# A Perceiver block on one core: one ScalarE copy and one group of VectorE operations change places in the order by hand

## The chip, the cores and the metric

The kernel runs on one core of a Trainium2 chip. The metric is the device time of one execution in microseconds (us): 1168.32 for the kernel before, the median of three runs (1166.94 to 1169.43). TensorE is the matrix engine, VectorE (DVE in the rows), ScalarE (ACT) and GpSimd (POOL) work on elements, and SyncE (SP) issues most DMAs. Each engine runs its own list of instructions in order, and the lists meet only in semaphores.

## The reference

x is (128, 32, 256), the context (128, 257, 256): 128 batches with 32 queries each. Three residual stages follow each other.

```python
x = x + xattn(layernorm(x), ctx, ctx)   # 16 heads of 16, softmax, no scaling of the scores
x = x + attn(layernorm(x))              # rms norm for q and k, rotary, sigmoid weights
x = x + ffn(layernorm(x))               # 8 experts, top 1, 160 places each, gelu
...
logits = tokens @ gate_w + gate_b
probs = softmax(logits); expert_idx = argmax(probs)
mask1 = one_hot(expert_idx, 8)
pos = sum(cumsum(mask1, axis=0) * mask1, axis=-1) - 1      # place in the expert's list
```

The sigmoid weights are divided by their sum. A token whose place is 160 or more is left out of the expert stage.

## The kernel before

The 4096 rows of x are 32 tiles of 128 rows, four batches each. A loop over bodies i = 0 to 33 works on three tiles at once: the cross attention of tile i (`xa`), the first half of the self-attention of tile i - 1 (`s1`, `t1`), and its second half with the routing of tile i - 2 (`s2`, `t2`); `q` marks bodies that prepare the queries and the context of tile i + 1. The choice of the expert lies one body later still (`t2 - 1`, from body 3). After the loop come the eight experts.

Each body has four quarters, j = 0 to 3, one for each batch of the tile. In each quarter TensorE runs `scores` (L423), keys of the next batch (L393), values of the next batch (L403), `transpose_probs` (L439) and `weighted_values` (the gather, L452), with short pieces of the other tiles in between (the dictionary `between`). The order on every engine is written out by hand. TensorE's order around the change is

- j = 0: scores, scores2 (L499, after the DMAs that lay `qkT` out block by block in `qbd2`), keys, values, transpose_probs, project_out of `att` (L461), gather
- j = 1: scores, transpose_queries (L375), keys, self_values (L514), values, more self_values, transposes, positions (L530, L531), transpose_probs, self_values, gather
- j = 3: scores, transpose of q and k (L491), keys, project_queries (L382), values, transpose of the routed rows into `y2t_ps` (L467), transpose_probs, gate (L522, reads `y2T`), project_v2 (L484), gather

VectorE runs in each quarter `maxima` (L929), `normalise` (L936, L940) and, but for j = 2, the copy `probsT` of the first half of the transposed probabilities out of PSUM (L946); the gather waits for it and for ScalarE's copy of the other half (L755). `norm_x_apply` (L910) makes `xn` for transpose_queries, and SP loads the next `xq` (L251) when it is done. `choose` is six small operations, each waiting for the one before it (L1071 to L1083): gate probabilities, their maximum, and the one-hot row `oh` of the expert. `residual1` (L972) reads what project_out left in PSUM and starts the chain to `y1`.

ScalarE runs in each quarter `exps` (L721), `keys` (L730), `values` (L746, the copy `vv` of the values of the next batch), `probsT` (L755) and the rounding of the context `context_hi` (L739). In j = 3 `queries` (L711) and the copy of `y2T` (`copy_rows`, L698) stand between keys and values.

Where a tile in PSUM has several readers in turn, TensorE waits for the last reader. Two such waits touch the change, in `scores`, at j = 0 for the values of the self-attention that were read out of `spare`, and in `weighted_values`:

```python
if j == 0 and t >= 2:
    pe.wait_ge(s["v2_done"], t - 1)
...
pe.wait_ge(s["ptb_evac" if c else "pta_evac"], b + 1)
```

Of the kernel before, what the change touches and what calls it, by code (L numbers as in the profile page):

```python
# [85 lines left out]
def build(nc, a, out):  # L86
    ctx = ExitStack()
    with ctx:
# [56 lines left out]
        y2T = sb("y2T", [P, C, P])  # L145
# [38 lines left out]
        spare2_c = score[:, 3, 0:C * P].rearrange("p (c n) -> p c n", c=C)  # L184
# [47 lines left out]
        def once(t, n=0):  # L232

            return t == n
# [448 lines left out]
        def _(act):  # L683
# [12 lines left out]
            def copy_rows(dst, src, ready, t, done):  # L696
                act.wait_ge(s[ready], t + 1)
                af(dst, src, ACT.Copy).then_inc(s[done], 1)  # L698
# [58 lines left out]
            def rows_hi(t):  # L757
                act.wait_ge(s["y1t_ps"], t + 1)
                act.wait_ge(s["v2_ps"], t)
                af(y1T_p[:, HI], spare_c, ACT.Copy).then_inc(s["y1T_hi"], 1)  # L760
# [43 lines left out]
            def body(i, half):  # L804
                q, xa, s1, s2 = stages(i)
                t1, t2 = i - 1, i - 2
                for j in range(TB):
                    ahead = xa and (j < TB - 1 or q)
                    ta, ja = (i, j + 1) if j < TB - 1 else (i + 1, 0)
                    if j == 3 and once(i):  # L810
                        act.wait_ge(s["scaled"], 2 * C)
                        weight_hi(aqk_p[:, HI, 0], aqk[:, 0, :])
                        weight_hi(aqk_p[:, HI, 1], aqk[:, 1, :])
                        weight_hi(av_p[:, HI], av[:, :, :])
                    if xa and (j < 2 or q):
                        context_hi(*((i, j + 2) if j < 2 else (i + 1, j - 2)))
                    if j == 0 and i >= 3:
                        gate_exp(t2 - 1)
                    if j == 1 and q:
                        copy_rows(xnT[:, :, :], sh_c, "qt_ps", i + 1, "xnT_done")  # L820
                    if j == 3 and s1:

                        act.wait_ge(s["qbd2_in"], 16 * HH * t1)
                        copy_rows(qkT[:, :, :].rearrange("p c n -> p (c n)"), shared[:, :], "qkt_ps", t1, "qkT_done")
                    if xa:
                        exps(i, j)
                    if ahead:
                        keys(ta, ja)
                    if j == 0 and s2:
                        sigmoid_tanh(t2)  # L830
                    if j == 2 and s2:
                        act.wait_ge(s["o2_ps"], t2)
                        copy_rows(att2[:, :, :], spare_c, "at2_ps", t2, "att2_done")
                    if j == 1 and s1:
                        squares(t1)
                    if j == 3 and q:
                        queries(i + 1, 1 - half)
                    if j == 3 and s2:
                        copy_rows(y2T[:, :, :], spare2_c, "y2t_ps", t2, "y2T_done")
                    if ahead:  # L840
                        values(ta, ja)
                    if j == 1 and s1:
                        rows_hi(t1)
                    if j == 0 and s2:
                        sigmoid_abs(t2)
                    if xa:
                        probsT(i, j)
                    if j == 0 and s2:
                        sigmoid_exp(t2)
# [26 lines left out]
        def _(dve):  # L876
# [55 lines left out]
            def normalise(t, j):  # L932
                b = TB * t + j
                for c in range(C):
                    dve.wait_ge(s["exp_done"], 2 * b + c + 1)
                    v.reciprocal(rsum[:, 2 * c:2 * c + 2], esum[:, 2 * c:2 * c + 2]).then_inc(s["rsum_done"], 1)  # L936
                    dve.wait_ge(s["rsum_done"], 2 * b + c + 1)
                    for g in range(2):
                        m = 2 * c + g
                        last = v.tensor_scalar(prob[:, m, 0:SM], prob[:, m, 0:SM], rsum[:, m:m + 1], None, ALU.mult)  # L940
                    last.then_inc(s["norm_done"], 1)

            def probsT(t, j):
                b = TB * t + j
                dve.wait_ge(s["pt_done"], 2 * b + 1)
                v.tensor_copy(probT[:, 0, :, :].rearrange("p n x -> p (n x)"), score[:, 0, :]).then_inc(s["pta_evac"], 1)  # L946
# [121 lines left out]
            def choose(t):  # L1068

                dve.wait_ge(s["ex_done"], t + 1)  # L1070
                v.reciprocal(rse[:, :], se[:, :]).then_inc(s["route_step"], 1)  # L1071
                dve.wait_ge(s["route_step"], 5 * t + 2)
                v.tensor_scalar(pr[:, :], ex[:, :], rse[:, 0:1], None, ALU.mult).then_inc(s["route_step"], 1)
                dve.wait_ge(s["route_step"], 5 * t + 3)
                v.tensor_reduce(row[:, 2 * D:2 * D + 1], pr[:, :], AX.X, ALU.max).then_inc(s["route_step"], 1)
                dve.wait_ge(s["route_step"], 5 * t + 4)
                v.scalar_tensor_tensor(eqr[:, :], pr[:, :], row[:, 2 * D:2 * D + 1], k["rank"], ALU.is_equal, ALU.mult
                                       ).then_inc(s["route_step"], 1)
                dve.wait_ge(s["route_step"], 5 * t + 5)
                dve.wait_ge(s["slot_done"], t)  # L1080
                v.tensor_reduce(top[:, :], eqr[:, :], AX.X, ALU.max).then_inc(s["top_done"], 1)
                dve.wait_ge(s["top_done"], t + 1)
                v.tensor_scalar(oh[:, :], eqr[:, :], top[:, 0:1], None, ALU.is_equal).then_inc(s["oh_done"], 1)  # L1083
# [35 lines left out]
            def body(i, half):  # L1119
                q, xa, s1, s2 = stages(i)  # L1120
                t1, t2 = i - 1, i - 2
                if xa:
                    maxima(i, 0)
                    context_lo(i, 2)
                if s1:
                    extract(t1)
                if once(i):
                    norm_x(1)
                if xa:
                    normalise(i, 0)  # L1130
                if q:
                    norm_x_apply(i + 1)
                if xa:
                    probsT(i, 0)
                if i >= 3:
                    choose(t2 - 1)
                if s1:
                    residual1(t1)
                if s1:
                    residual1_stats(t1)  # L1140
                    residual1_mean(t1)
                if once(i):
                    last_values()
                if s2:
                    sigmoid_product(t2)

                if xa:
                    maxima(i, 1)
                if s1:
                    norm1(t1)  # L1150
                if xa:
                    context_lo(i, 3)
                if xa:
                    normalise(i, 1)
                if xa:
                    probsT(i, 1)
                if i >= 3:
                    position(t2 - 1)
                if s1:
                    rows_lo(t1)  # L1160
                if s2:
                    inverse2(t2)
                    weigh2(t2)

                if xa:
                    maxima(i, 2)
                if s1:
                    evac_qk(t1)
                if xa:
                    normalise(i, 2)  # L1170
                if s1:
                    rope_products(t1)
                if q:
                    context_lo(i + 1, 0)
                if s1:
                    rope_add(t1)
                if once(i):
                    setup_scales()

                if s2:  # L1180
                    residual2(t2)
                if xa:
                    maxima(i, 3)
                if s2:
                    residual2_stats(t2)
                    residual2_mean(t2)
                if q:
                    context_lo(i + 1, 1)
                if s2:
                    norm2(t2)  # L1190
                if xa:
                    normalise(i, 3)
                    probsT(i, 3)
                if norms_ahead(i):
                    norm_x(i + 2)
                if s2:
                    logits(t2)
                if s1:
                    evac_v2(t1)
                if once(i):  # L1200
                    setup_parts()
# [174 lines left out]
```

## Time and profile before

| | |
|---|---|
| median of three runs | 1168.32 us |
| the profiled execution | 1169.43 us, span 1167.2 us |
| TensorE busy | 1089.2 us, 93% |
| TensorE weight loads | 921.2 us, 79% |
| VectorE busy | 890.8 us, 76% |
| ScalarE busy | 810.0 us, 69% |
| GpSimd busy | 252.8 us, 22% |
| mean granted TensorE clock | 0.973 |

The span is the part of the execution that the trace covers. Shares are means over the span, stages with different limits included: the loop over tiles ends at about 1070 us, and the experts follow. The end of a matmul is modelled, so two matmuls that follow closely overlap in the rows, and the time from start to start is the better measure of what one takes. The same holds for short operations of VectorE and ScalarE.

### The profile page before, as it was taken

To read this page: it belongs to the slowest core of one execution; us is meant where nothing else is said; L and a number is where in the kernel's file an instruction comes from. 1 tells how busy PE (TensorE), PEld (TensorE's weight loads), DVE (VectorE), ACT (ScalarE), POOL (GpSimd) and SP (SyncE) were. 2 spreads that over 40 slices of the span, in tenths; PEclk is the share of its full clock that TensorE was granted. 3 is DMA by queue.
4 is the path that set the end of the run, shared out by engine and by line. 5 is a ranking of instruction groups with operands and counts; after the bars stand their busy time and mean duration, and the time that the engine had idled before them with its cause. 6 is when DMAs were issued, how large, how long until landed. Compare 5 with 4: busy or idle time off the path is not lost. (4 is left out here: it accounts for less than half of the span.)

```text
span 1167.2 us, 42401 instructions
## 1 busy us (share of the span) xinstructions
PE 1089.2 (93%) x16905; PEld 921.2 (79%) x16905; DVE 890.8 (76%) x2654; ACT 810.0 (69%) x2441; POOL 252.8 (22%) x565
## 2 busy tenths in 40 slices
PE   6899999999999999999999999999999999853996
PEld 5678788888888888888888888877888888732996
DVE  5778888888888888888888888888888888841111
ACT  5677777778777787777787777877777777620221
POOL 0001221222222222222222222222122222222111
PEclk9899999999999999999999999999999999975998
DMA  5443411222212211112211111112111111001573
GB/s 136 120 113 95 169 48 59 64 64 60 61 57 59 61 59 42 54 57 55 57 42 53 55 56 58 56 57 58 39 57 54 53 57 35 16 10 36 179 255 104
DMA packets 71922, 82.26 MB, mean 70 GB/s; under 512 B 16987, under 2 KB 50732, under 8 KB 71728
## 3 DMA queue, kind: packets, MB, share of 16 engines
q1 hardware_dynamic: 65280, 75.19, 21.8%
q0 software_dynamic: 3200, 3.71, 0.9%
q8 instruction: 135, 2.21, 0.8%
q10 hardware_dynamic: 3248, 0.66, 0.3%
q14 instruction: 59, 0.48, 0.1%
HBM read 64.79 MB, written 16.56 MB: 70 GB/s over the span
## 5 line engine op out<-in xcount | busy, mean ns | idle before, releaser
L721 ACT ACTIVATE prob<-score,nmx 128x257 f32<-128x257 f32 x512 | 236.1, 476 | 121.0 <-DVE nmx L929 120.9
L393 PE MATMUL kps<-ctx_p,wk_p 128*128 128x256 f32 x1536 | 215.5, 290 | 0.6 <-issue 0.6
L929 DVE TENSOR_REDUCE nmx<-score 128x2 f32<-128x514 f32 x256 | 165.3, 687 | 64.3 <-PE score L423 64.3
L403 PE MATMUL vps<-wv_p,ctx_p 128*128 128x256 f32 x1536 | 213.9, 289 | 0.0
L393 PEld LDWEIGHTS kps<-ctx_p,wk_p 128*128 128x128 f32 x1536 | 196.1, 192 | 18.7 <-issue 13.9
L403 PEld LDWEIGHTS vps<-wv_p,ctx_p 128*128 128x128 f32 x1536 | 193.4, 192 | 0.9
L940 DVE TENSOR_SCALAR prob<-prob,rsum 128x256 f32<-128x256 f32 x512 | 159.6, 355 | 9.2
L1255 POOL TENSOR_TENSOR rstd<-ve,const 128x1 f32<-128x1 f32 x64 | 53.0, 829 | 481.1 <-DVE ve L983 271.3
L439 PE MATMUL score<-const,prob 128*128 128x128 f32 x1024 | 147.7, 279 | 5.3 <-DVE prob L940 3.7
L439 PEld LDWEIGHTS score<-const,prob 128*128 128x128 f32 x1024 | 112.6, 141 | 20.4 <-DVE prob L940 18.3
L730 ACT ACTIVATE kT<-kps,b_k 128x256 f32<-128x256 f32 x256 | 108.7, 484 | 28.1 <-PE kps L393 26.8
L739 ACT ACTIVATE ctx_p<-ctxT,nlast 128x256 fp32r<-128x256 f32 x256 | 119.6, 536 | 2.3 <-DMA ctxT<-in_ctxT 1.4
L921 DVE SCALAR_TENSOR_TENSOR ctx_p<-ctxT,nlast,ctx_p 128x256 fp32r<-128x256 f32 x256 | 111.8, 478 | 6.2 <-ACT ctx_p L739 6.2
L721 ACT ACTIVATION_READ_ACCUMULATOR prob<-score,nmx 128x1 f32 x512 | 105.0, 205 | 0.0
L452 PEld LDWEIGHTS gather<-probT,vv 128*32 128x32 f32 x4096 | 71.0, 109 | 30.1 <-issue 22.1
L452 PE MATMUL gather<-probT,vv 128*32 128x64 f32 x4096 | 92.4, 225 | 2.2 <-DVE probT L946 0.7
L746 ACT ACTIVATE vv<-vps 128x512 f32<-128x512 f32 x128 | 80.2, 627 | 18.4 <-PE vps L403 18.4
L423 PE MATMUL score<-kT,qz 32*64 32x257 f32 x2048 | 88.9, 402 | 0.4 <-issue 0.3
L946 DVE COPY probT<-score 128x512 f32<-128x512 f32 x96 | 66.3, 691 | 26.6 <-PE score L439 23.8
L755 ACT ACTIVATE probT<-score 128x512 f32<-128x512 f32 x128 | 80.0, 625 | 7.5 <-PE score L439 6.0
L867 ACT ACTIVATE hid<-score,ffb 128x160 f32<-128x160 f32 x64 | 20.9, 392 | 67.1 <-PE score L653 66.2
L514 PEld LDWEIGHTS shared<-v2a,th 32*32 32x32 f32 x4096 | 44.4, 108 | 21.8 <-issue 11.2
(150 smaller groups left out, 1747.7 us busy)
## 6 DMA issues: line engine op xcount, KB each, us to landing
ctxT<-in_ctxT SPq DMA_DIRECT2D x128, 257.0 KB, 3.0
w<-in_w SPq DMA_DIRECT2D x16, 1024.0 KB, 8.5
xq<-in_x SPq DMA_DIRECT2D x32, 128.0 KB, 2.0
xr<-in_x SPq DMA_DIRECT2D x32, 128.0 KB, 2.1
qbd<-qkT SPq DMA_DIRECT2D x256, 16.0 KB, 1.8
out<-row SPq DMA_DIRECT2D x32, 128.0 KB, 2.0
slots<-row SPq DMA_DIRECT2D x10, 257.0 KB, 5.4
x_a<-slots SPq DMA_DIRECT2D x8, 129.0 KB, 2.1
```

Of the source, the lines that this page charges most:

```text
L393: last = mm(kps[:, c, :], wk_p[:, x, n, c * P:(c + 1) * P], ctx_p[:, g, y, n, :], start=(n, x) == (0, LO), stop=(n, y) == (C - 1, LO))
L403: last = mm(vps[:, c, :], ctx_p[:, g, x, n, c * P:(c + 1) * P], wv_p[:, y, n, :], start=(n, x) == (0, LO), stop=(n, y) == (C - 1, LO))
L423: last = mm(score[64 * e:64 * e + 64, m, 0:S], qz[rows, half, e, j, :, :].rearrange("p h q -> p (h q)"), kT[rows, b_slot(j), e, :], start= ...
L439: last = nc.tensor.transpose(score[:, 2 * c, at:at + P], prob[:, 2 * c + g, n * P:(n + 1) * P], k["ident"])
L452: last = mm(gather[32 * g:32 * g + 32, c, :, j * L:(j + 1) * L], vv[:, b_slot(j), n, c * P + 32 * g:c * P + 32 * g + 32], probT[:, c, n, 2 ...
L721: last = af(prob[:, m, :], score[:, m, 0:S], ACT.Exp, bias=nmx[:, m:m + 1], scale=1.0, accum_out=esum[:, m:m + 1])
L730: last = af(kT[:, j % 2, c, 0:SM], kps[:, c, :], ACT.Identity, bias=b_k[:, c:c + 1], scale=1.0)
L739: last = af(ctx_p[:, g, HI, c, :], ctxT[:, r, c, g, 0:SM], ACT.Identity, bias=nlast[:, c, b:b + 1], scale=1.0)
L746: af(vv[:, j % 2], vps[:, :, :], ACT.Copy).then_inc(s["v_evac"], 1)
L921: last = v.scalar_tensor_tensor(ctx_p[:, g, LO, c, :], ctxT[:, r, c, g, 0:SM], nlast[:, c, b:b + 1], ctx_p[:, g, HI, c, :].bitcast(F32), A ...
L929: v.tensor_reduce(nmx[:, 2 * c:2 * c + 2], score[:, 2 * c:2 * c + 2, 0:S], AX.X, ALU.max, negate=True).then_inc(s["max_done"], 1)
L940: last = v.tensor_scalar(prob[:, m, 0:SM], prob[:, m, 0:SM], rsum[:, m:m + 1], None, ALU.mult)
```

## The change

On ScalarE, in quarter j = 3, the copy of `y2T` moves behind the copy of the values `vv` (and behind `rows_hi`, which runs at j = 1 only). On VectorE, in quarter j = 0, `choose` moves from behind `probsT` to ahead of it, and `norm_x_apply` from ahead of `probsT` to behind it. No operation, wait or buffer is added or removed.

```diff
@@ ScalarE, body
                     if j == 3 and q:
                         queries(i + 1, 1 - half)
-                    if j == 3 and s2:
-                        copy_rows(y2T[:, :, :], spare2_c, "y2t_ps", t2, "y2T_done")
                     if ahead:
                         values(ta, ja)
                     if j == 1 and s1:
                         rows_hi(t1)
+                    if j == 3 and s2:
+                        copy_rows(y2T[:, :, :], spare2_c, "y2t_ps", t2, "y2T_done")
@@ VectorE, body
                 if xa:
                     normalise(i, 0)
+                if i >= 3:
+                    choose(t2 - 1)
+                if xa:
+                    probsT(i, 0)
                 if q:
                     norm_x_apply(i + 1)
-                if xa:
-                    probsT(i, 0)
-                if i >= 3:
-                    choose(t2 - 1)
                 if s1:
                     residual1(t1)
```

## Rows read from the trace of the kernel before

**Rows 1.** The page, part 1: busy us, share of the span, instructions.

```profile
PE 1089.2 (93%) x16905; PEld 921.2 (79%) x16905; DVE 890.8 (76%) x2654; ACT 810.0 (69%) x2441; POOL 252.8 (22%) x565
```

**Rows 2.** Busy time by stretch: us, then each engine's, clock, DMA share, GB/s.

```profile
110.00:991.00 881.00, 864.88 (x14338) 727.30 (x14340) 754.52 (x2267) 684.54 (x2076) 209.29 (x478) 1.00 0.20 60
...
338.57:369.49 30.92, 30.85 (x518) 25.89 (x510) 26.85 (x82) 24.39 (x75) 7.43 (x17) 1.00 0.19 56
```

**Rows 3.** Line L375 from 110 to 991 us: durations, first and last start.

```profile
L375 PE MATMUL shared<-const,xn x56: 272/300/329, 118.7 to 966.7; 128*128 128x128 f32 x56
```

**Rows 4.** TensorE's waits from 110 to 991 us: total, times, longest.

```profile
PE shared L499 <- DMA qbd<-qkT: 13.2, 13, 1.7
```

**Rows 5.** Timeline of j = 3, no DMA wait: start, us, engine, operation, count.

```profile
358.89 0.42 PEld L439 LDWEIGHTS score<-const,prob 128*128 128x128 f32 x4 [0.23 <-DVE prob L940]
...
358.95 0.45 ACT L698 ACTIVATE y2T<-score 128x256 f32<-128x256 f32 x1
359.21 0.67 ACT L746 ACTIVATE vv<-vps 128x512 f32<-128x512 f32 x1
359.51 0.52 PEld L522 LDWEIGHTS shared<-gw,y2T 128*128 128x128 f32 x4 [0.21 <-issue]
...
359.69 0.69 ACT L755 ACTIVATE probT<-score 128x512 f32<-128x512 f32 x1
...
359.98 0.97 PE L484 MATMUL score<-av_p,y1T_p 128*128 128x256 f32 x6
...
360.88 0.69 PE L452 MATMUL gather<-probT,vv 128*32 128x64 f32 x32
...
360.99 0.42 DVE L1016 TENSOR_TENSOR v2a<-score,r_v 128x256 f32<-128x256 f32 x1 [0.24 <-PE score L484]
...
361.56 0.69 PE L423 MATMUL score<-kT,qz 32*64 32x257 f32 x16
```

**Rows 6.** Timeline of j = 0 that follows it, and the start of j = 1.

```profile
366.14 0.62 DVE L940 TENSOR_SCALAR prob<-prob,rsum 128x256 f32<-128x256 f32 x2
...
366.67 0.41 DVE L910 TENSOR_SCALAR xn<-xq,mv_q,rstd_q 128x256 f32<-128x256 f32 x1
366.81 0.42 PEld L439 LDWEIGHTS score<-const,prob 128*128 128x128 f32 x4 [0.30 <-DVE prob L940]
366.99 0.68 DVE L946 COPY probT<-score 128x512 f32<-128x512 f32 x1
...
367.10 0.33 SPq L251 DMA_DIRECT2D xq<-in_x  x1
...
367.59 0.15 DVE L1071 RECIPROCAL rse<-se 128x1 f32<-128x1 f32 x1
...
368.26 0.69 PE L452 MATMUL gather<-probT,vv 128*32 128x64 f32 x32
...
368.84 0.42 DVE L972 TENSOR_TENSOR x<-shared,xr 128x256 f32<-128x256 f32 x1
...
369.50 0.44 PE L375 MATMUL shared<-const,xn 128*128 128x128 f32 x2
...
370.77 1.29 DVE L929 TENSOR_REDUCE nmx<-score 128x2 f32<-128x514 f32 x2
```

**Rows 7.** Timeline of j = 0 in a tile with a DMA wait.

```profile
520.10 1.07 PE L499 MATMUL shared<-qbd,qkT 128*32 128x256 f32 x16 [1.24 <-DMA qbd<-qkT]
...
524.72 0.69 DVE L946 COPY probT<-score 128x512 f32<-128x512 f32 x1 [1.02 <-PE score L439]
```

**Rows 8.** Timeline of TensorE, end of j = 1.

```profile
374.22 1.13 PE L439 MATMUL score<-const,prob 128*128 128x128 f32 x8
375.28 0.53 PE L514 MATMUL shared<-v2a,th 32*32 32x17 f32 x40
```

**Rows 9.** Timeline of TensorE, end of j = 2, another body.

```profile
350.74 1.03 PE L439 MATMUL score<-const,prob 128*128 128x128 f32 x8
351.62 1.03 PE L461 MATMUL shared<-ao,att 128*128 128x256 f32 x4
```

## The prediction

> **What bounds the kernel now.** I read the profile in four steps. First the page's busy shares: TensorE 93%, VectorE 76%, ScalarE 69% [rows 1]. TensorE leads, but a share of the whole span does not say whether a wait of 0.1 us on it counts, so the second view is busy time by stretch. From 110 to 991 us the loop over tiles is in its steady state, TensorE is busy for 864.88 of 881.00 us, and its granted clock is 1.00, the upper level (2.4 GHz), through every wait of that stretch. One tile, 338.57 to 369.49 us, takes 30.92 us with TensorE busy for 30.85 [rows 2]. Such a tile has no idle to speak of, so whatever makes TensorE start later there is paid in full unless a later wait gives it back. Third, the starts of the query transpose (L375, two matmuls in each tile): 56 from 118.7 to 966.7 us, so 28 tiles, 27 intervals, 31.4 us each on the mean [rows 3]. The steady stretch thus holds 27 x (31.4 - 30.92) = 13.0 us over the bare tile. Fourth, the waits of TensorE say where nearly all of that is: 13.2 us in 13 tiles, longest 1.7, ahead of the self-attention scores (L499), for the eight small DMAs that lay qkT out in qbd2 [rows 4]. So there are two kinds of tile, about 16 without that wait and 13 with one of 1.0 us on the mean, and each edit has to be costed in both. The page's chain covers mostly the expert stage at the end, so I go by the order of instructions in one tile instead.
>
> **Edit 1: ScalarE copies y2T after vv (quarter j = 3).** It removes and adds no instruction; y2T and vv change places. In a tile without the DMA wait [rows 5] y2T starts at 358.95, shows no idle before it and ends at 359.40. The gate's weight load starts at 359.51, 0.11 after. The transposes ahead of it on TensorE are four, whose second half starts at 358.89 and is loaded by 359.31; the second transpose group of [rows 9] passes on after 0.88 us for eight, 0.44 for four, so without y2T the gate could start at about 359.35 to 359.40. So y2T is what the gate waits for already, although the page shows hardly any wait there: the modelled ends of the transposes cover it. The price of the swap is then the start-to-start time of the copy that goes ahead: vv starts at 359.21, the next copy at 359.69, so 0.48 us. (Its 0.67 us of duration overlaps with the next one and is the upper bound; 0, if the gate did not wait, the lower.) I take 0.48, as these are the very instructions. vv's own input is ready, since TensorE's value projection ended before the row transposes. The probT copy (359.69) comes after both and does not move, nor does anything behind it on ScalarE. VectorE's logits wait for the gate and slip with it, ahead of v2a, which waits for the longer project_v2.
>
> By the Trainium skill, "ScalarE: Activation LUTs", section "What ACT_TABLE_LOAD costs", a copy with immediate scale takes 186 ns plus 0.833 ns for each element of a row, and neighbours overlap by about 93 ns; an estimate from that is 0.52 us for 512 elements, 1.2 us more over 29 tiles. The trace has 0.48 and an overlap of 0.19, so I go by the row.
>
> What is late next: the gate holds project_v2 behind it (L484, 359.98), which holds both the gather (L452, 360.88) and VectorE's v2a (ends 361.41). The next tile's scores (L423) wait for v2a and start at 361.56 [rows 5]. There is no gap in this run, so 0.48 arrives at the next tile's first scores, and from there at VectorE and ScalarE, which wait for these scores. In a tile with the DMA wait it is given back at L499: the DMAs hang on qkT, which is copied earlier in j = 3, so TensorE comes 0.48 later to the same landing.
>
> **Edit 2: VectorE runs choose ahead of the probT copy and the query norm behind it (j = 0).** Again no instruction is added. In the tile without a DMA wait [rows 6], VectorE goes without a break from the last normalise (366.14) to xn (366.67), probT (366.99), choose (367.59) and residual1 (368.84). choose, six small dependent operations, takes 368.84 - 367.59 = 1.25 us, and xn 0.32. In the new order choose starts at 366.67, probT at 366.67 + 1.25 = 367.92, and ends 0.69 later at 368.61. The gather of j = 0 needs it and starts at 368.26 now. With 0.05 for the semaphore it starts at 368.66, so 0.40 us later; xn follows at 368.52 and residual1 again at 368.84, as the sum of the three is the same. Nothing is gained downstream: the maxima of j = 1 (370.77) start when they did. Bounds: 0, where the copy waited for TensorE anyway, and 0.93 (1.25 less 0.32) if TensorE had no slack before the gather.
>
> Some of the 0.40 comes back in j = 1. The eight transposes there take 1.06 us to the next start [rows 8] against 0.88 in j = 2 [rows 9]. The next operation is of another form, which takes part of the 0.18; I count 0.07 as a wait for the second normalise, which VectorE now meets. Left: 0.33. The query transpose (L375) at 369.50 moves to 369.90 and still finds xn, which ends at 368.93. SP's load of the next xq (367.10) waits for xn and goes out about 1.85 later, at 368.95; behind it in SP's queue stands the xr load, which waits for the statistics after residual1, and then the context loads, so the queue is not held up, and xq is read only at the end of j = 3. POOL's slot numbers need top, now earlier, but they stand behind the power for residual1 and start as before. choose's own input (ex) is made by ScalarE ahead of the exponentials of j = 0, so it is there when normalise is done.
>
> In a tile with the DMA wait [rows 7] the copy stood 1.02 us idle for TensorE's transposes, so choose fits in front at no cost. Sizing that over all tiles: TensorE meets a DMA wait 0.48 later (edit 1), what is left of it moves the transposes later and so covers the 0.40, and 0.24 was always free, since the second half of the transposes of j = 0 stood 0.30 for VectorE [rows 6]. About 0.48 + 0.40 + 0.24 = 1.12 us of each DMA wait is then hidden behind the new delays.
>
> **Sum.** choose moves in bodies 3 to 31 and y2T matters in bodies 2 to 30, 29 each. A bare tile goes from 30.92 to 30.92 + 0.48 + 0.33 = 31.73 us: 29 x 0.81 = +23.5 us. Of the 13.0 us that waits cost before, I estimate that 2.3 stay (the part above 1.12 of waits that reach 1.7, and stalls elsewhere): -10.7. Net +12.8 us on the span of 1167.2, so 1180.0, and with the 2.2 us outside the span 1182.2. The profiled execution was the slowest of the three runs (1169.43 against the median of 1168.32), so against the median the same sum gives 1181.1. I say 1181, 1.1% slower. The expert stage and the first two bodies don't change.
>
> **Rivals.**
> A. Only edit 1 counts: choose is hidden in all tiles, as it is in [rows 7]. Then the bare tile is 31.40, about 0.72 of each DMA wait is hidden, and the sum is 29 x 0.48 = 13.9 less some 6, +8: 1176. For it: 13 tiles have that idle. Against: [rows 6] shows none.
> B. Only edit 2 counts, because the gate is not waiting for y2T and takes the swap for nothing: 29 x 0.33 less about 4 of DMA wait, +6: 1174. For it: the page names hardly any wait of the gate. Against: 0.11 us between the end of y2T and the gate's load.
> C. Faster: choose fills VectorE's idle before the probT copy in every tile, residual1 and with it the maxima of j = 1 come earlier, and TensorE no longer waits in the transposes of j = 1. This is worth at most 0.18 a tile, 29 x 0.18 = 5.2 us: 1163. It decides only where the copy waits by 1.25 us or more for TensorE, and where y2T costs nothing; the tile of [rows 6] has neither.
> D. No change: the DMA landing, which neither edit moves, sets the tile, so both delays vanish behind it: 1168. True for 13 of 29 tiles, and then only up to 1.12 us.
> E. Both cost their upper ends: 0.67 and 0.93, with the waits hidden: 29 x 1.6 = 46 less 13, +33: 1201. The gather's slack in [rows 6] speaks against the second.
>
> **How the numbers follow.** Forecast 0.66, A 0.12, B 0.08, E 0.03, D 0.04, C 0.07. A difference within 0.2% (2.3 us) can't be told from none. A and B are slower too: slower 0.89, same 0.04, faster 0.07. The range takes in B at its low end and, above the forecast, gather delays and residual waits half as large again as I took them (some 6 us): 1172 to 1187. It leaves out C, D and E.
>
> **What would show it.** In the changed profile a tile without a DMA wait should be 31.7 us instead of 30.92. On ScalarE y2T should start 0.48 after vv, and the gate's load 0.11 after y2T ends, now with a visible wait for y2T. VectorE's probT of j = 0 should start 1.25 after xn's old place, and the gather 0.05 after it ends, with a wait for probT listed on TensorE (some 29 times, 0.3 each). The wait for qbd should fall from 13.2 us to about 2 in the steady stretch. Wrong would be: a bare tile of 31.4 (edit 2 free), of 31.25 (edit 1 free), or qbd landings that move later with the rest, so that the waits stay and the time passes 1190.

## The result and the profile after

The changed kernel takes 1187.37 us, median of six runs (1186.1 to 1190.12), against 1168.87 us (1166.94 to 1173.36, six runs) for the kernel before: ratio 1.016, 95% interval 1.0139 to 1.0181. It is slower by 18.5 us. The forecast was 1181 with a range to 1187: the direction held, the size did not.

The profiled execution after took 1189.84 us, 20.4 more than that of before, which is the number to set beside the sums below. First the shares of the page, part 1, to be held against [rows 1]:

```profile
PE 1096.9 (92%) x16905; PEld 923.9 (78%) x16905; DVE 896.2 (75%) x2654; ACT 809.6 (68%) x2441; POOL 252.5 (21%) x565
```

The counts are those of before, and TensorE's share fell only from 93 to 92%. The page as a whole hides the change well. The next two views show it: busy time by stretch (one tile without a DMA wait, and the 27 tile intervals of the steady stretch), and the starts of the query transpose (L375).

```profile
345.44:377.33 31.89, 30.91 (x518) 25.93 (x510) 27.11 (x82) 24.39 (x74) 7.43 (x17) 1.00 0.19 54
121.60:983.70 862.10, 835.01 (x13778) 699.80 (x13770) 731.72 (x2188) 658.93 (x1998) 200.35 (x459) 1.00 0.20 57
```

```profile
L375 PE MATMUL shared<-const,xn x56: 272/300/331, 121.6 to 983.9; 128*128 128x128 f32 x56
```

The bare tile went from 30.92 [rows 2] to 31.89 us, with TensorE busy for the same time; the mean interval of L375 went from 31.40 [rows 3] to 31.93. So nearly every tile is now a bare one. The waits of TensorE from 120 to 1000 us (total, times, longest) say what came and what went, against [rows 4]:

```profile
PE shared L522 <- ACT y2T L698: 13.4, 27, 0.8
PE gather L452 <- DVE probT L946: 11.7, 28, 0.4
...
PE shared L499 <- DMA qbd<-qkT: 0.2, 1, 0.2
```

Two waits of some half a microsecond in every tile have come, and the DMA wait of 13.2 us in 13 tiles is gone. The timeline of j = 3 after (compare [rows 5]):

```profile
365.74 0.42 PEld L439 LDWEIGHTS score<-const,prob 128*128 128x128 f32 x4 [0.23 <-DVE prob L940]
...
365.81 0.67 ACT L746 ACTIVATE vv<-vps 128x512 f32<-128x512 f32 x1
366.29 0.46 ACT L698 ACTIVATE y2T<-score 128x256 f32<-128x256 f32 x1
...
366.86 0.52 PEld L522 LDWEIGHTS shared<-gw,y2T 128*128 128x128 f32 x4 [0.70 <-issue]
366.89 0.58 PE L522 MATMUL shared<-gw,y2T 128*128 128x8 f32 x4 [0.49 <-ACT y2T L698]
...
367.33 0.96 PE L484 MATMUL score<-av_p,y1T_p 128*128 128x256 f32 x6
...
368.22 0.69 PE L452 MATMUL gather<-probT,vv 128*32 128x64 f32 x32
...
368.90 0.69 PE L423 MATMUL score<-kT,qz 32*64 32x257 f32 x16
```

y2T starts 0.48 us after vv, the gate's load 0.11 after y2T ends. From the second half of the transposes (365.74) to the next scores (368.90) it is 3.16 us, before 361.56 - 358.89 = 2.67: 0.49 more, all of it ahead of the gate. And j = 0 after (compare [rows 6]):

```profile
342.26 0.42 PEld L439 LDWEIGHTS score<-const,prob 128*128 128x128 f32 x4 [0.29 <-DVE prob L940]
...
343.23 0.23 DVE L1083 TENSOR_SCALAR oh<-eqr,top 128x8 bf16<-128x8 f32 x1
343.37 0.68 DVE L946 COPY probT<-score 128x512 f32<-128x512 f32 x1
...
343.97 0.40 DVE L910 TENSOR_SCALAR xn<-xq,mv_q,rstd_q 128x256 f32<-128x256 f32 x1
...
344.17 0.56 PEld L452 LDWEIGHTS gather<-probT,vv 128*32 128x32 f32 x32 [0.79 <-issue]
344.20 0.69 PE L452 MATMUL gather<-probT,vv 128*32 128x64 f32 x32 [0.42 <-DVE probT L946]
344.29 0.42 DVE L972 TENSOR_TENSOR x<-shared,xr 128x256 f32<-128x256 f32 x1
```

From the second half of the transposes (342.26) to the gather (344.20) it is 1.94 us, before 368.26 - 366.81 = 1.45: again 0.49. The copy ends at 344.05, so the gather starts 0.15 behind it.

**Where the 20.4 us are.** 27 bare intervals longer by 0.98 make 26.5 us. The waits were worth 13.0 before and are worth 862.1 - 27 x 31.90 = 0.8 now, 12.2 back. So the steady stretch is 14.3 longer (862.1 against 847.8). The other 6.1 lie in the first 120 us (2.9) and behind the last query transpose (3.2).

### The profile page after: what moved, and what is told of

Read it like the earlier page. It is cut to its first block and busy times, and to the rows that moved or that the text cites. A ratio compares the mean times of both kernels' runs of the same rounds, so it can differ in the third digit from the quotient of the medians.

```text
span 1187.6 us, 42401 instructions
## 1 busy us (share of the span) xinstructions
PE 1096.9 (92%) x16905; PEld 923.9 (78%) x16905; DVE 896.2 (75%) x2654; ACT 809.6 (68%) x2441; POOL 252.5 (21%) x565
## 5 line engine op out<-in xcount | busy, mean ns | idle before, releaser
L940 DVE TENSOR_SCALAR prob<-prob,rsum 128x256 f32<-128x256 f32 x512 | 165.0, 365 | 9.1
```

## The experiments

Twelve kernels were run. A short name for each: the times are medians of unprofiled and profiled runs together, each with its ratio to the kernel before on the same chip; the tile is a bare one of its trace, and the last column is the length of the same 27 tile intervals in that trace (847.8 before, 862.1 after).

| run | us | ratio, 95% interval | bare tile | 27 intervals |
|---|---|---|---|---|
| edit 1 alone | 1170.22 | 1.0028 (1.0009 to 1.0047) | 31.40 | 849.2 |
| edit 2 alone | 1175.61 | 1.0064 (1.0039 to 1.0089) | 31.40 | 850.6 |
| before, L499 late | 1157.94 | 0.9908 (0.9878 to 0.9938) | 30.93 | 836.4 |
| after, L499 late | 1186.21 | 1.0155 (1.0123 to 1.0187) | 31.90 | 862.7 |
| before again | 1168.61 | 1.0008 (0.9985 to 1.0031) | 30.92 | 846.0 |
| gate twice | 1178.31 | 1.0092 (1.0055 to 1.0128) | 31.38 | 851.5 |
| query transpose thrice | 1182.54 | 1.0121 (1.0088 to 1.0153) | 31.35 | 859.8 |
| xn, choose, probT | 1182.56 | 1.0116 (1.0088 to 1.0144) | 31.73 | 860.8 |
| probT, xn, choose | 1175.50 | 1.0072 (1.0048 to 1.0096) | 31.00 | 848.1 |
| before, project_v2 first | 1142.91 | 0.9788 (0.9765 to 0.9811) | 30.54 | 825.9 |
| after, project_v2 first | 1160.83 | 0.9939 (0.9917 to 0.9961) | 31.02 | 839.5 |
| context rounding later | 1142.17 | 0.9776 (0.9752 to 0.9800) | 30.48 | 824.7 |

The 27 intervals of "query transpose thrice" and of "xn, choose, probT" hold one long one each (36.5 and 35.2 us), in which the granted clock was at the lower level for 3.4 us.

### Each edit alone

```diff
@@ ScalarE (edit 1 alone)
-                    if j == 3 and s2:
-                        copy_rows(y2T[:, :, :], spare2_c, "y2t_ps", t2, "y2T_done")
                     if ahead:
                         values(ta, ja)
                     if j == 1 and s1:
                         rows_hi(t1)
+                    if j == 3 and s2:
+                        copy_rows(y2T[:, :, :], spare2_c, "y2t_ps", t2, "y2T_done")
```

> Edit 1 alone (y2T after vv on ScalarE; VectorE as before). Theory S (shared cover): each edit adds 0.49 us to a bare tile, and both are paid back out of the same DMA waits ahead of L499, of which one edit alone can cover about 0.73 us each. The bare tile is then 31.41 us, the sum 29 x 0.49 = 14.2 less about 6 of waits, +8 us: 1177. Rival P (plain sum): the two edits' costs simply add up to the measured 18.5, so one of the two alone is far from +8, as edit 1 alone may be free or take it all. Rival G: the gate does not wait for y2T, bare tile 30.92, time 1169.

Measured: 1170.22, 2.6 us slower than before, and a bare tile of 31.40. TensorE's waits from 110 to 991 us:

```profile
PE shared L522 <- ACT y2T L698: 13.1, 27, 0.7
```

The wait for y2T is there with its full price, 0.48 in 27 tiles, and L499 has no wait left in the list, where some 7 us of it (13.2 less 6) were expected to stay. The steady stretch is 849.2 us long against 847.8. So edit 1 pays for itself almost to the last: it adds 13 us of waits at the gate and takes 12 away at L499.

Edit 2 alone is the hunk on VectorE of the change.

> Edit 2 alone (choose, probT, xn on VectorE; ScalarE as before). Theory S: the gather of j = 0 starts 0.49 us later in a bare tile (0.40 forecast, 0.09 more between the end of the probT copy and the gather's first weight load), bare tile 31.41, waits cover about 6 us of 14: +8 us, 1177. With edit 1's own +8 that makes 16, less than the 18.5 of both, as both draw on the same waits. Rival P: +8 to +18, so that e1 and e2 add up to 18.5. If the stretch before 120 us, where xn moves alone, is longer by 1 us or more here and not with edit 1 alone, that part belongs to xn.

Measured: 1175.61, 8 us slower, as theory S had it, bare tile 31.40. Here the DMA waits stay (total, times, longest):

```profile
PE gather L452 <- DVE probT L946: 8.2, 20, 0.4
PE shared L499 <- DMA qbd<-qkT: 8.0, 12, 1.2
```

In eight of the 28 tiles the wait for the copy is not listed, as TensorE comes late enough from L499. The trace puts less into the steady stretch than the medians say: it is 2.8 us longer, so 10.2 of the 13.0 came back, and another 3.5 lie behind the last query transpose (204.2 against 200.7), where traces of one kernel differ too. The two alone make 2.6 + 8 = 10.6 us, both together 18.5: not a plain sum, since both are paid from the same 13 us. The steady stretches say it more clearly: 1.4 and 2.8 alone, 14.3 together.

### L499 late

```diff
@@ TensorE, the pieces between the main steps
-                    (0, 0): s2 and (lambda: (turn("relu_done", t2 + 1), scores2(t2))),
+                    (0, 1): s2 and (lambda: (turn("relu_done", t2 + 1), scores2(t2))),
```

> The kernel before with the self-attention scores (L499) moved on TensorE from ahead of the keys of j = 0 to behind them, some 1.5 us later, past nearly all late landings of the qbd DMAs. Theory S: the 13 waits of the steady stretch go and take their 11 to 12 us with them, tiles are 30.9 us throughout: 1157. Rival A: ScalarE's tanh (L771), which waits for these scores, becomes late and holds the second probT copy and the gather: no gain or a loss, 1168 to 1175.

Measured: 1157.94, ratio 0.9908. Busy time by stretch, 110 to 991 us:

```profile
110.00:991.00 881.00, 879.46 (x14581) 736.84 (x14582) 764.70 (x2307) 691.35 (x2105) 209.11 (x482) 1.00 0.20 60
```

TensorE is busy for 879.46 of 881.00 us where it was 864.88 before [rows 2]. The late landings are still in the trace (in eight tiles), but nothing waits for them.

> The changed kernel with the same move of L499. Theory S: almost no DMA wait is left in the changed kernel, so there is nothing to gain: 1186 to 1187, tiles 31.90 us. The distance to the kernel before with the same move is then the full cost of the two edits, 29 x 0.98 = 28 us and some 2 to 4 outside the steady stretch, about 30 us, against 18.5 where the waits pay part of it. Rival P: the distance stays near 18.5.

Measured: 1186.21, nothing gained, as expected. The distance between the two is 28.3 us: this is what the two edits cost where no wait pays part of it. In the steady stretches it is 862.7 - 836.4 = 26.3 us, 0.97 for each interval.

### The kernel before again

> The kernel before once more, for a second profile of it. Theory S: the changed kernel's profile is 20.4 us longer than that of before, 14.3 of it in the steady stretch; of the other 6, some 4 are chance, as the half-clock periods of the first 120 us and of the stretch ahead of the experts vary from run to run. A second profile of before then shows a tail of 204 us after the last query transpose instead of 200.7, and again some 8 to 10 tiles with landings of qbd later than 24 us after the query transpose. Rival T: the tail belongs to the change, and this one is 200.7 again.

Measured: 1168.61. The wait for qbd was 11.2 us in 14 tiles, and late landings in ten tiles as before. The tail behind the last query transpose was 201.8 us, nearer to the 200.7 of before than to 204, which by itself favours rival T. But over the traces of all kernels the tail runs from 200.6 to 206.4 us with no order by edit: 200.6 and 201.1 in the two with project_v2 first, one without and one with both edits, 204.4 in the kernel before with L499 late. The granted clock of the stretch ahead of the experts goes along; in busy time by stretch it was 0.83 before and is 0.77 after:

```profile
983.70:1086.40 102.70, 76.52 (x1219) 60.34 (x1211) 63.04 (x191) 47.11 (x139) 23.75 (x60) 0.77 0.07 19
```

There the two last bodies leave TensorE idle for a quarter of the time, and it falls to the lower of its levels (1.2 GHz) for 48 us before and 61 after. The first 120 us vary too: L375 stands at 121.6 us after, at 117.4 with L499 late. So of the 6.1 us outside the steady stretch about 1.5 belongs to the edits: the interval ahead of the steady stretch is 31.7 us against 30.7 (y2T of body 2, choose of body 3), and the scores that follow choose of body 31 come 0.5 later. The rest is of the size of the spread between traces.

### The same delay at two other places

```diff
@@ TensorE, gate (gate twice: 0.44 us more, same result)
-                for c in range(C):
-                    last = mm(shared[:, 0:E], y2T[:, c, :], gw[:, c, :], start=c == 0, stop=c == C - 1)
+                for again in range(2):
+                    for c in range(C):
+                        last = mm(shared[:, 0:E], y2T[:, c, :], gw[:, c, :], start=c == 0, stop=c == C - 1)
@@ TensorE, transpose_queries (query transpose thrice: 0.42 us more, same result)
-                for c in range(C):
-                    last = nc.tensor.transpose(sh_c[:, c], xn[:, c * P:(c + 1) * P], k["ident"])
+                for again in range(3):
+                    for c in range(C):
+                        last = nc.tensor.transpose(sh_c[:, c], xn[:, c * P:(c + 1) * P], k["ident"])
```

Theory F came from laying the packet records of edit 1 alone over those of before. The DMA view of two stretches of 1.1 us in the same body, first before (453.3 to 454.4), then with edit 1 alone (452.9 to 454.0), each from 22 us after the body's query transpose; its second line is GB/s in 40 slices, then the queues with packets, MB and share:

```profile
GB/s 0 0 0 0 0 0 0 596 0 0 0 37 56 56 112 94 75 56 56 19 0 0 0 0 0 0 0 0 186 112 261 298 372 335 298 298 447 261 372 298
...
q8 instruction: 1, 0.02, 6.5%
```

```profile
GB/s 0 0 0 0 0 0 0 0 0 56 37 93 93 112 75 38 75 19 0 0 0 0 0 0 0 0 745 112 298 298 298 410 298 335 335 261 372 261 410 150
...
q8 instruction: 1, 0.02, 5.4%
```

The single high slice is one packet of 16 KB on the instruction queue, and the block of 37 to 112 GB/s is the last of the eight DMAs. Before, the packet starts ahead of the block, and this DMA lands 3.46 us after its issue; with edit 1 it starts behind it, and the DMA lands after 1.80.

> The kernel before with the gate's matmuls run twice over (the same result, 0.44 us more of TensorE in each tile at the end of j = 3; both edits absent). Theory F (fetch): the late landings of qbd come from one 16 KB instruction packet that meets the last of the eight DMAs at 22.2 to 22.8 us after the query transpose; what comes later at this place on TensorE pushes the packet behind them. The landings are then at 22.9, the 13 us of waits go, and 29 x 0.44 = 12.8 us of work cost nearly nothing: 1169 to 1171. Theory S as it was forecast (waits stay and merely cover the delay): 12.8 less 6, 1175. Rival: full price, 1181.

Measured: 1178.31 with a wide spread (1173.12 to 1184.15), worse than theory F said (1169 to 1171), between what the forecast would have given (1175) and the full price (1181). Its trace has 3.7 us more in the steady stretch and the longest tail of all (206.4). The wait for qbd fell to 4.1 us in eight tiles, but seven landings are late still, in other tiles than before (12, 19, 20 and 21 among them).

> The kernel before with the query transpose of j = 1 run three times over (the same result, 0.42 us more of TensorE in each tile, at the start of j = 1). Everything behind it moves together, the qbd DMAs and the instruction packet too, so by theory F the late landings stay and the 0.42 us are paid in full but for what is idle in j = 1 (0.1 or less): 30 x 0.4 = 12, 1177 to 1181, with some 13 waits for qbd in the steady stretch. Rival: any delay on TensorE is free before 1.1 us of wait, whatever its place: 1170.

Measured: 1182.54, the wait for qbd 11.3 us in 12 tiles. By the medians the same 0.4 us, put where everything moves together, is paid in full: 13.8 us, where 29 x 0.43 is 12.5. Its trace is less clear: one long interval makes 4.1 of the 12.0 us in the steady stretch, and the other 26 are 7.9 longer, where 26 x 0.43 is 11.2. "Any delay is free before a wait of 1.1 us" is wrong either way.

Counted over all fourteen traces: a packet of the instruction queue that starts 0.97 to 1.60 us after the eighth DMA's issue goes with a landing later than 2.9 us (1.80 is normal), one from 1.60 on, with few exceptions, does not. In the four kernels with y2T behind vv (edit 1 alone, after, and the two others made from after) no landing from 110 to 991 us is late; in the ten with y2T ahead it is 7 to 11 each.

The single packet records show how. In the body above, before, the 16 KB packet takes 1.14 us, from 453.50 to 454.64. Of the DMA's 32 packets of 512 bytes, 30 have started by 453.84, and the last two start at 454.63 and 454.70, when the long one is over. It is the same in all 97 late landings that have such a packet near them: it takes 0.88 to 1.56 us, 30 of the 32 start ahead of its end, and two within 0.06 us of its end. In the 56 landings that are not late although such a packet starts within 2 us of the issue, all 32 have started 1.65 us after it. So two packets are held until the long one is over. They start 0.8 us later than normal in the body above, and the landing is 1.66 us later: where the rest comes from stays open.

The difference by order holds also for the pair with project_v2 first, whose gate starts at the same time with both orders, so it is not the gate's own start that moves the packet. What differs there is when y2T is done. In bodies 4, 5, 14, 15, 16, 25 and 26 of the fourteen traces the packet starts 1.2 to 1.6 us behind the end of y2T in 84 of 85 cases, with either order on ScalarE and on TensorE. That TensorE's passing of the wait for y2T moves it is read from this distance, not tried by itself; the doubled gate moves the packets among the instructions too, and so does not tell.

By the Trainium skill, "Runtime: NRT & Kernel Launch", section "Instruction fetch mechanics", each sequencer refills its instruction memory in blocks of 16 KiB by its own DMA queue, and the cost of a crossing is mostly hidden. The packets here have that size, and the trace agrees for TensorE: 115 of them passed from 110 to 991 us before, and TensorE's waits with no releaser make 1.0 us in all. A DMA of another queue that met one landed 1.5 to 2.0 us later in that trace.

### The order on VectorE

```diff
@@ VectorE, j = 0 (xn, choose, probT)
                     norm_x_apply(i + 1)
-                if xa:
-                    probsT(i, 0)
                 if i >= 3:
                     choose(t2 - 1)
+                if xa:
+                    probsT(i, 0)
@@ VectorE, j = 0 (probT, xn, choose)
-                if q:
-                    norm_x_apply(i + 1)
                 if xa:
                     probsT(i, 0)
+                if q:
+                    norm_x_apply(i + 1)
                 if i >= 3:
                     choose(t2 - 1)
```

> The kernel before with choose ahead of the probT copy of j = 0, but xn left ahead of both. The copy then starts 0.32 us later than with edit 2, the gather too: 0.81 instead of 0.49 over the bare tile. A bare tile of 31.73, time 29 x 0.32 = 9 us above edit 2 alone less what waits give back, 1180 to 1185. Rival: moving xn behind the copy is what costs (SP's xq load or the query transpose), so that this one is no slower than edit 2 alone, 1175 or less.

Measured: 1182.56, bare tile 31.73, as expected: another 0.33 for 0.32 of work ahead of the copy. The slope is one to one, so xn behind the copy saves and does not cost.

> The kernel before with xn alone moved to the end of the group (probT, choose left behind it in this order: probT, xn, choose). The probT copy comes up to 0.32 us earlier where it is not waiting for TensorE, and nothing waits for it at that point; the query transpose comes 2 us later than xn. Expected: no difference, 1167 to 1169, tiles 30.92. Rival: the later xq load on SP or xn itself costs 0.1 us or more a tile: 1171 or more.

Measured: 1175.50 (1171.90 to 1178.57), ratio 1.0072, where no difference was expected. In a bare tile of VectorE's timeline:

```profile
303.02 0.62 DVE L940 TENSOR_SCALAR prob<-prob,rsum 128x256 f32<-128x256 f32 x2
303.68 0.69 DVE L946 COPY probT<-score 128x512 f32<-128x512 f32 x1
304.29 0.40 DVE L910 TENSOR_SCALAR xn<-xq,mv_q,rstd_q 128x256 f32<-128x256 f32 x1
304.60 0.15 DVE L1071 RECIPROCAL rse<-se 128x1 f32<-128x1 f32 x1
...
305.85 0.42 DVE L972 TENSOR_TENSOR x<-shared,xr 128x256 f32<-128x256 f32 x1
```

The copy starts 0.66 after the last normalise; the operation behind the normalise started 0.53 after it in [rows 6]. The missing 0.13 are put down to a wait for TensorE's transposes that xn covered; residual1 comes that much later, and the tile is 31.00. That explains 0.08 x 29 = 2.3 us, not the 8 of the medians. The profiled run is the fastest of the six (1171.90), and its steady stretch is as long as that of before; what the slower ones lose stays open.

### Two moves that beat both

```diff
@@ TensorE, (3, 3), with L499 late
-                    (3, 3): lambda: (s2 and (turn("logit_done", t2 + 1), gate(t2)),
-                                     s1 and (spare_free(xa, i, 3), project_v2(t1))),
+                    (3, 3): lambda: (s1 and (spare_free(xa, i, 3), project_v2(t1)),
+                                     s2 and (turn("logit_done", t2 + 1), gate(t2))),
@@ VectorE, end of j = 3
-                if s2:
-                    logits(t2)
                 if s1:
                     evac_v2(t1)
+                if s2:
+                    logits(t2)
```

> The kernel before with L499 behind the keys, project_v2 ahead of the gate on TensorE and v2a ahead of the logits on VectorE. The gate's wait for y2T (0.13 us over the transposes) and the wait of the next scores for v2a (0.08) are then covered: bare tile 30.93 - 0.2 = 30.7, 29 x 0.2 = 6 us under the run with L499 late alone (1158): 1152. Rival: the wait for the probT copy of j = 3 on ScalarE (L755) takes their place, as the gather comes no later than the gate did, and nothing is gained: 1158.

Measured: 1142.91, ratio 0.9788, 9 us better than expected; bare tile 30.54. In its timeline of j = 3 the gate no longer stands behind y2T:

```profile
320.30 0.42 PEld L439 LDWEIGHTS score<-const,prob 128*128 128x128 f32 x4 [0.23 <-DVE prob L940]
...
320.68 0.77 PEld L484 LDWEIGHTS score<-av_p,y1T_p 128*128 128x128 f32 x6
...
321.51 0.51 PE L522 MATMUL shared<-gw,y2T 128*128 128x8 f32 x4
...
321.94 0.69 PE L452 MATMUL gather<-probT,vv 128*32 128x64 f32 x32
...
322.57 0.69 PE L423 MATMUL score<-kT,qz 32*64 32x257 f32 x16
```

From the second half of the transposes to the next scores it is 2.27 us against 2.67 before. The 0.40 is about twice the gaps around the gate that were counted. Set against [rows 5], it is 0.24 ahead of the first of the two operations (0.38 us to its weight load, for 0.62), 0.11 from there to the gather (1.26 for 1.37) and 0.05 from the gather to the scores (0.63 for 0.68).

> The changed kernel with L499 late and project_v2 ahead of the gate. If edit 1 costs only because the gate holds project_v2 and the next scores behind it, its 0.49 us vanish here: bare tile 31.90 - 0.49 - 0.2 = 31.2, 1186 less 20 = 1166, and the distance to the same kernel without the edits is that of edit 2 alone, 29 x 0.49 = 14 us. Rival: y2T late costs by another way too (its reader, the logits, the chain to the expert's place): 1180.

Measured: 1160.83, bare tile 31.02: with project_v2 first, edit 1 costs nothing, and the distance to the same kernel without the edits is 0.48 a tile, that of edit 2 alone. By the medians it is 17.9 us, by the two traces 14.5, 13.7 of it in the steady stretch. Of the two new waits, from 110 to 991 us, only one is left:

```profile
PE gather L452 <- DVE probT L946: 12.1, 29, 0.4
```

```diff
@@ VectorE, j = 0 (as project_v2 first, and the context rounding later)
                     maxima(i, 0)
-                    context_lo(i, 2)
...
                 if q:
                     norm_x_apply(i + 1)
+                if xa:
+                    context_lo(i, 2)
```

> As f1, and VectorE rounds the context of j = 2 (L921) after xn of j = 0 instead of ahead of the extraction of the attention. The normalise of j = 0 ends some 0.4 us sooner, and the second half of the transposes, which stands 0.24 to 0.30 for it, goes on at once: bare tile 30.45, 7 us under f1, 1145. Against it: the probT copy of j = 0 then starts 0.2 us later than now and the gather, which edit 2 showed to be close behind it, may lose what the transposes gain: 1152.

Measured: 1142.17, bare tile 30.48, no better than the run it was made from (1142.91) beyond what the measurement tells. The transposes of j = 0 no longer wait (0.11 gained to the gather), but the maxima of j = 1 start 0.11 later and half of the gain is lost there: the tile is 0.06 shorter.

## Why the prediction was wrong

**Direction and places: right.** Both waits appeared where they were put, at the gate and at the gather of j = 0, in nearly every tile, and the granted clock of the steady stretch stayed at 1.00. Rivals A and B are refuted by the two edits alone (31.40 each, not 30.92), C and D by the time, E by the bare tile (0.98 longer, not 1.6).

**Edit 1, 0.48: right in size.** Measured 0.48 alone and 0.49 together. That the price hangs on project_v2 and the next scores behind the gate is shown by the run with project_v2 first, where it vanishes.

**Edit 2, 0.33: too small, 0.48 alone and 0.49 together.** Two terms of it failed. "With 0.05 for the semaphore" was 0.15 from the end of the copy to the first matmul, in each of the 28 tiles: 0.12 to its weight load, near to the gate's own 0.11 in [rows 5], which would have been the row to take. And "I count 0.07 as a wait for the second normalise" in j = 1 came back as nothing. Before, and then after, with the query transpose at 369.50 and 345.44:

```profile
375.74 0.76 PE L452 MATMUL gather<-probT,vv 128*32 128x64 f32 x32
```

```profile
350.18 1.07 PE L439 MATMUL score<-const,prob 128*128 128x128 f32 x8
351.18 0.53 PE L514 MATMUL shared<-v2a,th 32*32 32x17 f32 x40
351.68 0.70 PE L452 MATMUL gather<-probT,vv 128*32 128x64 f32 x32
```

The step behind the transposes did come sooner, 1.00 us after their start for 1.06 in [rows 8], but the gather of j = 1 starts 6.24 us after the query transpose both times. Together 0.16, over 29 tiles 4.7 us, the larger part of what was missed.

**The waits, "-10.7": 12.2 back, but by another mechanism.** The text had TensorE come later to the same landing, with 1.12 us of each wait covered. In fact the late landings went away with edit 1: they held 11.5 of the 13.2 us, in ten tiles. Had they stayed, edit 1 alone would have kept 13.2 - 13 x 0.48 = 7 us of wait, and it kept none. That so much came back as forecast is partly luck. With edit 2 alone, where the landings do stay, the cover works in the steady stretch at least as well as it was put (2.8 us left of 13); that the medians gave just the 8 expected is not a proof of it, as they hold some 5 us from elsewhere. And a wait pays only for a delay that lies between the DMA's issue and its reader, or beside the wait in the same quarter: the query transpose thrice moved issue and reader together and still waited 11.3 us.

**Outside the steady stretch, nothing beyond two tiles: 6.1 us in the profiles**, of which some 4.6 are within the spread of the traces. The medians, 18.5 apart, hold about 2 less of it.

The sum after: 29 x 0.98 = 28.4, less 12.2, is 16.2, and 18.5 is measured; the forecast had 23.5 less 10.7. The high end, 1187, was half as much again of the wrong terms, but did not allow for the ends of the kernel.

## What to carry to other kernels

Where TensorE is 98% busy in the steady stretch, an operation that ends 0.1 us ahead of its reader is already on the path: read end to start between each pair of producer and consumer, and take the latency for a new wait from a wait of the same kind on the same engine. Cost two delays both where waits can pay for them and where not, as they share the same slack: alone 2.6 and 8 us, together 18.5, and 28.3 once the slack was used otherwise. And look ahead of a reader that waits for what can pass it: moving the independent project_v2 ahead of the gate and the scores behind the keys was worth 2.1%.

## What the hardware showed that was not expected

A DMA of 16 KB in 32 packets, normally landed 1.80 us after its issue, took 3.2 to 4.1 us in ten tiles of the kernel before, in each of two traces. With one exception (2.13) a 16 KB packet of the instruction queue started 0.97 to 1.6 us after the same issue each time, took 0.9 to 1.5 us, and the last two of the 32 packets started only when it was over. A reordering on ScalarE that moved this packet by half a microsecond made all ten land in less than 2.3 us. So the landing time of a small DMA near the path depended here on where in the tile the instruction packets fell, and with it on edits that touch neither.
